# Four batches: laps written out in place of an engine loop

## The edit

`every_batch` calls `iteration` five times in plain Python, so that each engine's program holds all laps one after the other. A lap's index is a Python number, so every wait compares with a constant, and the transfers that load a batch and store its result have constant addresses. What each lap computes, and its order, are the same.

```diff
 class Lap:
-    def __init__(self, plus, register=None):
-        self.plus, self.register = plus, register
+    def __init__(self, index):
+        self.plus = index
 
     def times(self, per, k=0):
-        fixed = self.plus * per + k
-        return fixed if self.register is None else self.register * per + fixed
-
-
-def every_batch(first_norm, iteration, eng):
-    first_norm(Lap(0))
-    iteration(Lap(0), None, Lap(1))
-    with eng.Fori(0, B - 2) as i:
-        iteration(Lap(1, i), Lap(0, i), Lap(2, i))
-    iteration(Lap(B - 1), Lap(B - 2), None)
-    iteration(None, Lap(B - 1), None)
+        return self.plus * per + k
+
+
+def every_batch(first_norm, iteration):
+    laps = [Lap(i) for i in range(B)]
+    first_norm(laps[0])
+    for i in range(B + 1):
+        iteration(laps[i] if i < B else None, laps[i - 1] if i else None, laps[i + 1] if i + 1 < B else None)
...
                 row = b.times(T)
-                src = x[bass.ds(row, T), :] if b.register is not None else x[row:row + T, :]
+                src = x[row:row + T, :]
...
                     row = b.times(T, 512 * half)
-                    dst = out[bass.ds(row, 512), :] if b.register is not None else out[row:row + 512, :]
+                    dst = out[row:row + 512, :]
...
-            every_batch(first_norm, iteration, eng)
+            every_batch(first_norm, iteration)
```

More of the change, by code:

```diff
@@ L437, in _ @@
             sp.dma_start(att_d[CAP:T].rearrange("(t p) c -> p t c", p=P), GA[:, 0:KT, :]).then_inc(s_w[0], 16)
-            every_batch(lambda n: None, iteration, eng)
+            every_batch(lambda n: None, iteration)
             eng.wait_ge(s_out[0], 32 * B)
```

## The program it belongs to

```python
h = _L0_tok_ref(x, ...)                       # pooling: tanh(x @ W1 + b1) @ W2, softmax over tokens, x * weight
h = h + _L0_attn_ref(_layernorm(h), ...)      # RWKV block
h = h + _L0_ffn_ref(_layernorm(h), ...)       # attention over half of the tokens

# _L0_attn_ref
xn = layer_norm(x); xx = token_shift(xn)      # xk, xv, xr mix xn and xx
k, v, sr = xk @ Wk.T, xv @ Wv.T, sigmoid(xr @ Wr.T)
x = x + (sr * wkv(time_decay, time_first, k, v)) @ Wo.T     # wkv: a scan over the tokens
kf = square(relu(xk2 @ Wk_ffn.T))             # 1024 wide; xk2, xr2 from a second norm
x = x + sigmoid(xr2 @ Wr_ffn.T) * (kf @ Wv_ffn.T)

# _L0_ffn_ref
gate = sigmoid(tokens @ Wg)
_, idx = top_k(gate, 512)                     # half of the tokens of a batch
attn_in = take_along_axis(tokens, idx)
q, k, v = attn_in @ Wq, attn_in @ Wk, attn_in @ Wv          # 16 heads of 16
o = softmax(q @ k.T / 4) @ v @ Wo
out.at[idx].set(o * gate[idx])                # the other tokens get 0
```

## The kernel as it stood

| what | value |
| --- | --- |
| time, median of 3 runs | 1279.79 us (1276.97 to 1280.29) |
| profiled execution, span from first to last instruction | 1275.3 us |
| instructions | 10094 |
| TensorE matmul busy | 832.5 us (65%) |
| VectorE busy | 698.4 us (55%) |
| ScalarE busy | 421.2 us (33%) |
| GpSimd busy | 132.4 us (10%) |
| mean granted TensorE clock | 0.798 |

### One profiled run, no edit

One profiled execution on the slowest core, in us unless ns is written; L12 is line 12 of the kernel. 1 busy time (PEld: TensorE's weight loads), 2 busy tenths in 40 slices (PEclk: granted clock), 3 DMA queues, 4 the chain that ended last, 5 costly groups with the idle time before them and its releaser, 6 DMA issues. The chain is left out here.

```text
span 1275.3 us, 10094 instructions
## 1 busy us (share of the span) xinstructions
PE 832.5 (65%) x3008; PEld 475.7 (37%) x3008; DVE 698.4 (55%) x1265; ACT 421.2 (33%) x538; POOL 132.4 (10%) x147
## 2 busy tenths in 40 slices
PE   3803894465579896374569898283479898045792
PEld 2302564223234575132224575141224565022332
DVE  4686236935983434944895342962895533605611
ACT  1430550130356551131337443121245443010270
POOL 3000001310000200410000020320000030210002
PEclk8856897688569998687669999587768999575897
DMA  6000000171000210063000120046000020162002
GB/s 243 0 0 1 1 1 0 35 142 24 3 3 9 67 42 1 21 133 48 3 1 3 54 62 1 13 116 72 2 0 3 1 83 0 35 131 34 3 3 82
DMA packets 28026, 47.01 MB, mean 37 GB/s; under 512 B 3373, under 2 KB 16935, under 8 KB 27696
## 3 DMA queue, kind: packets, MB, share of 16 engines
q1 hardware_dynamic: 21824, 29.51, 9.6%
q0 software_dynamic: 6144, 16.79, 6.5%
HBM read 28.72 MB, written 19.66 MB: 38 GB/s over the span
## 5 line engine op out<-in xcount | busy, mean ns | idle before, releaser
L1457 DVE TENSOR_REDUCE NM<-PC 128x2 f32<-128x1024 f32 x64 | 74.6, 1220 | 104.0 <-PE PC L718 104.0
L718 PE MATMUL PC<-KS,QS 128*128 128x512 f32 x128 | 56.1, 552 | 92.4 <-DMA KS<-qk_d 79.5
L667 PE MATMUL PA<-WVF,VR 128*128 128x256 f32 x512 | 112.1, 379 | 0.0
L654 PE MATMUL PA<-MA,WKF 128*128 128x512 f32 x256 | 111.7, 592 | 0.0
L761 PE MATMUL PC<-QS,KS 128*128 128x512 f32 x256 | 94.7, 488 | 25.1 <-DMA QS<-max_d 22.4
L452 POOL TENSOR_TENSOR RS<-VE,HALF 128x4 f32<-128x4 f32 (+2 forms) x16 | 26.5, 1658 | 780.0 <-DVE VE L1339 492.6
L740 PE MATMUL PA<-KS,QS 128*128 128x512 f32 x128 | 68.1, 597 | 55.1 <-DVE NM L1463 52.5
L667 PEld LDWEIGHTS PA<-WVF,VR 128*128 128x128 f32 x512 | 97.1, 190 | 15.2 <-issue 2.2
L1463 DVE TENSOR_REDUCE NM<-PA 128x1 f32<-128x512 f32 x128 | 80.7, 681 | 19.1 <-PE PA L740 19.0
L1067 ACT ACTIVATE PR<-PC 128x1024 f32<-128x1024 f32 x64 | 62.0, 1021 | 55.0 <-PE PC L761 55.0
L761 PEld LDWEIGHTS PC<-QS,KS 128*128 128x128 f32 x256 | 51.7, 228 | 75.2 <-ACT PR L1067 18.4
(11 more groups left out here) (166 smaller groups left out, 1544.9 us busy)
## 6 DMA issues: line engine op xcount, KB each, us to landing
QS<-qk_d POOLq DMA_DIRECT2D x24, 256.0 KB, 9.3
KS<-qk_d SPq DMA_DIRECT2D x24, 256.0 KB, 19.5
XIN<-in_x SPq DMA_DIRECT2D x4, 1024.0 KB, 5.7
qk_d<-PR POOLq DMA_DIRECT2D x8, 512.0 KB, 3.6
qk_d<-OT SPq DMA_DIRECT2D x8, 512.0 KB, 3.1
out_tokens<-H SPq DMA_DIRECT2D x8, 512.0 KB, 3.3
SEL<-kept_d SPq DMA_DIRECT2D x4, 512.0 KB, 3.8
att_d<-SEL SPq DMA_DIRECT2D x4, 512.0 KB, 2.9
```

The lines of the kernel that those rows point to most:

```text
L654: m = pe.matmul(dst, WKF[:, c, P * f:P * f + P], MA[:, c, TQ * q:TQ * q + TQ], start=c == 0, stop=c == CH - 1)
L667: m = pe.matmul(dst[:, C * j:C * j + C], HID[:, f, P * t:P * t + P], WVF[:, f, :], start=f == 0, stop=f == NF - 1)
L718: m = pe.matmul(dst[:, i, :], QS[:, h // 2, P * t:P * t + P], KS[:, h, :], start=True, stop=True)
L1457: dve.tensor_reduce(NM[:, 2 * n:2 * n + 2, h], src, AX.X, ALU.max, negate=True)\
```

## Expected

No single engine was taken to bound the kernel; hand-offs between engines set the laps. Two laps at 0.1 us and perhaps 1 us for three loop edges, about 1 us off 1279.79, gave 1278.8 us, range 1275.0 to 1282.5.

## On the chip

Faster: a run takes 0.61% less time than it did.

The kernel got faster, which was not forecast: 1271.65 us (median, 1270.56 to 1272.56) beside 1279.26 us of the kernel before, a ratio of 0.9939 with a 95% interval of 0.9923 to 0.9954. A second comparison in more rounds gave 1271.64 beside 1277.59 us, ratio 0.9955 (0.9941 to 0.9970).

The account below looks back on a forecast made before the run.

Parts of the forecast that it names:

- That no engine bounds the kernel and the hand-offs set the time: Whole kernel: TensorE, VectorE and ScalarE hand each other small tiles in fixed order; time is a sum of laps.
- That only the loop's two laps are touched: Batches 1 and 2, each beside the previous batch's attention, alone run in the loop; the rest already compares with constants.
- the loop lap: Stretch starting at 508.41, from the gate rows through the whole attention to the last feed-forward gate matmul: 244.93 us.
- the lap with constants: Stretch starting at 801.86, from the gate rows through the whole attention to the last feed-forward gate matmul: 244.84 us.
- register waits cost at most 0.1 us a lap: In the two loop laps: engines have time for register waits while waiting for each other; at most 0.1 us each.
- That the jump back costs 1.4 us ahead of the kept tokens: Gate rows to turning of the kept tokens: 36.49 us around the jump back, 35.12 us around the exit, 1.4 us more.
- That a later wait takes this back: After the kept tokens: whole laps differ by only 0.1 us, so a later wait absorbs the 1.4 us.
- That about 1 us would be won in all: Whole kernel: two laps at 0.1 us and perhaps 1 us for three loop edges, about 1 us in 1279.79.
- That a written-out lap could lose 1.3 us and end near 1282 us: After the kept tokens: 209.72 us with constants, 208.44 in the loop; two such losses end near 1282.4 us; slower chance 0.08.

Follow-up runs that it names:

- the hint at the loop's top: Kernel before with one more instruction at the loop's top on each engine (hint_back_edge=True): 1277.09 us beside 1277.18 us, ratio 0.9981.

## Afterwards

### Why the prediction was wrong

Some words first. The gate rows are the transposes of a batch's gate values on TensorE, and a round is the stretch from the gate rows of one batch to those of the next. The kept tokens are the 512 tokens of a batch that its attention works on: they are stored, loaded back, turned (transposed) and projected to Q. The first scores are the first products of Q and K.

The measured cause is VectorE's part of the loop. With VectorE alone written out and the loop kept on the other four engines the kernel took 1269.99 us beside 1277.59 us before (ratio 0.9951, 0.9931 to 0.9972), as much as the whole change gained (0.9955 in the same comparison). With the loop on VectorE alone the ratio was 0.9984, but its interval (0.9959 to 1.0010) does not separate it from that of the changed kernel. VectorE's register waits and its jump make the Q projection of the attention start late, at 37.3 to 39.8 us behind the gate rows in the two traces of the kernel before, in place of 36.8 to 37.0. In these traces TensorE's clock then stays at half (0.50) up to 43 us in place of 40, the first scores mostly start later, and the clock is mostly late there as well. The round from gate rows to gate rows takes 293.5 in place of 290.2 us for batch 1, and 285.4 or, once, 282.1 in place of 282.5 us for batch 2. In the first two traces the two rounds are 6.22 us shorter together; measured were 7.6 us in the first comparison and 5.95 us in more rounds.

- *That no engine bounds the kernel and the hand-offs set the time* held: busy times are the same within 1 us, and the gain lies in waits and in the clock between them.
- *That only the loop's two laps are touched* held for the program, but a lap is not what was compared. **The step that failed is the one that compared "the loop lap" with "the lap with constants" from one batch's gate rows to the next gate matmul, 244.93 beside 244.84 us, and concluded that register waits cost at most 0.1 us a lap.** The stretch counted as constant starts in the loop's second trip: VectorE made the ranks and the norm ahead of it with register waits still. It had the same 0.3 us delay (12.37 us from the gate rows to the norm; 12.05 with constants) and the same late clock (0.50 up to 43 us). Both sides of the comparison were slow, so it showed nothing. With constants throughout, both stretches take about 242 us (750.77 - 509.11 = 241.66, 1041.18 - 799.25 = 241.93). That the two sides agreed to 0.1 us was luck in part: in a second trace of the kernel before they took 245.01 and 241.52 us. A clean stretch was at hand in the first trace: from the gate rows of batch 0 to its norm, 12.07 us with constants, 12.38 in the loop. It would have given 0.3 us a lap, and still not the 3 us.
- *That the jump back costs 1.4 us ahead of the kept tokens* held in size: with all laps written out but their waits still against registers, the tokens were turned 35.04 in place of 36.49 us behind the gate rows. The prediction named no cause: the jump of VectorE fetches two packets of program text while the kept tokens are stored and loaded, and the load lands after 4.5 in place of 3.7 us.
- *That a later wait takes this back* came out as forecast as long as the registers stay: that same kernel, without the jump, took 1276.68 us, no gain (ratio 0.9995, 0.9977 to 1.0014). What took it back in its trace was the clock, which still came back late (0.50 up to 43 us), and not a wait. It was wrong to carry it over to the whole change, where both delays go, the 0.3 us ahead of the norm and the 1.4 us at the jump. The two do not add up: for batch 1 the registers without the jump were enough to be late.
- *That about 1 us would be won in all* was therefore short by the two rounds of about 3 us each: 0.1 us a lap was put for what came to 3.31 and 2.91 us a round.
- *That a written-out lap could lose 1.3 us and end near 1282 us* did not come; in the changed kernel the stretch from the kept tokens to the gate matmul is 1041.18 - 834.02 = 207.16 us, shorter than either before.

What fell on the way: that the third of a microsecond ahead of the norm is by itself the cause. With register waits there alone on VectorE the kernel took 1272.39 us, with a plain delay of 0.25 us 1272.01 us, and with VectorE's other waits on registers 1270.96 us, all beside 1278.31 us: all keep the gain. In these the Q projection began at 37.0 to 37.5 us, and the clock was late in one round of six, which was short all the same.

What stays open: with starts from 37.3 to 37.5 us the clock came back early in some rounds and late in others, and what decides there is not settled. With registers on all engines and no jump it was late in both rounds (37.3 us). The other engines' registers add 0.1 us between the kept tokens and the Q projection and 0.3 us from the RWKV block's output projection to the attention's, but in the round of batch 1 alone; with VectorE alone written out both are still there, and that round is short. No run kept all of VectorE's register waits without its jump and gave the other engines constants. That the late clock makes the round long, and does not merely go with it, rests on the traces: the clock at the first scores sorts all 33 rounds of eleven traces by length, 0.50 to 0.54 in the long ones and 0.83 to 1.00 in the short ones, but no run changed the clock alone. And a round can change its length by chance: that of batch 0 took 292.55 us in one trace of the changed kernel and 288.89 in another.

### What to carry to other kernels

Before you use one stretch of a trace as the control of another, follow each engine to see whether it is in the form that you think it is: here VectorE's last loop instructions lay inside the "constant" stretch, the norm among them, whose first transpose came 12.37 us behind the start of the stretch. Take a second trace before you build on an agreement of 0.1 us; here a second one moved the same stretch by 3.3 us. Here, where the clock granted to TensorE went between 0.50 and 1.00 inside one round, a Q projection half a microsecond later went with 3 us a round (37.32 us and 293.32, beside 36.79 and 290.14) or with nothing (37.34 and 290.18), and two delays, 0.3 and 1.4 us, did not add up to the 6.22 us of the first two traces. So look at the granted clock behind the delay, at the next place too where the engine starts again after a gap (here the first scores, 0.50 before and 0.85 after), and try the engine whose chain feeds the first matmul after the gap. Here it was enough to write out that one engine.

### What was not expected of the hardware

- VectorE's jump cost VectorE nothing that the trace shows (its next fill followed after 0.27 us with and without it), but the transfers beside its two fetches of program text were slower: a 512 KB load landed after 4.5 to 4.9 us in place of 3.7 to 3.8. With the loop on the four other engines alone no fetch fell into that moment. With the hint at the loop's top there was one fetch in place of two, and the load was back at 3.8 us.
- With waits against a register a small VectorE instruction (the cast of the ranks' first half) followed the one that it depends on after 0.39 in place of 0.20 us.
- The round of one batch comes in two lengths about 3 us apart, with nothing between them in eleven traces (290.1 to 290.4 and 293.3 to 293.7 us for batch 1; 281.9 to 282.8 and 285.4 to 285.5 us for batch 2), and the granted clock at the first scores says which: 0.83 to 1.00 in the short ones, 0.50 to 0.54 in the long ones.
